# The copy of the first keys without mask rows on ScalarE instead of GpSimd, and a newly drawn plan of all steps

**Profile.** How to read it: one execution, slowest core, us unless ns; L and a number is a source line. 1 busy time by engine, 2 the same in 40 slices (tenths; PEclk the granted TensorE clock), 3 DMA queues, 4 the chain that set the end, 5 groups by cost and what they waited for, 6 DMA issues and landing times.

```text
span 159.1 us, 3470 instructions; the slowest of 8 cores (157.4 to 159.1 us)
## 1 busy us (share of the span) xinstructions
PE 150.1 (94%) x1175; PEld 130.5 (82%) x1175; DVE 125.2 (79%) x425; ACT 82.8 (52%) x162; POOL 28.6 (18%) x83
## 2 busy tenths in 40 slices
PE   5979999999999987879999999999999999999992
PEld 4668999999999974456696796697979999999992
DVE  1377898987669998999987889878758998965563
ACT  4253678421532174397998998794823144322310
POOL 3703480002070049240030030200000020000000
PEclk9996999999999999999999999999999999999999
DMA  5699400000000000000000000000000000010001
GB/s 78 177 318 271 169 2 2 0 4 0 0 0 6 2 0 0 0 4 0 0 2 4 0 0 4 0 0 4 2 0 6 0 0 0 4 33 0 0 4 33
DMA packets 2849, 4.49 MB, mean 28 GB/s; under 512 B 400, under 2 KB 1680, under 8 KB 2832
## 3 DMA queue, kind: packets, MB, share of 16 engines
q1 hardware_dynamic: 2832, 4.27, 9.8%
HBM read 4.01 MB, written 0.26 MB: 27 GB/s over the span
## 4 chain that ended last, share of the span: by engine, by line
PE 78%; DVE 10%; DMA 4%; issue 2%; POOL 2%; ACT 1%; SPq 1%; DVEq 0%
PE bank L1221 20%; PE bank L1166 12%; PE bank L1167 10%; PE bank L1168 10%; PE bank L1279 5%; PE bank L1308 5%; DMA w_raw<-in_experts_dram 4%; DVE mx L1068 3%; PE bank L1291 3%; PE bank L1296 2%; PE bank L1254 2%; PE bank L1322 2%; PE bank L1312 2%; DVE hid L963 2%; PE bank L1292 2%
## 5 line engine op out<-in xcount | busy, mean ns | idle before, releaser
L1166 PE MATMUL bank<-x_hi,w_hi 128*128 128x256 f32 x144 | 45.3, 315 | 0.4 <-DVE hid L963 0.2
L1167 PE MATMUL bank<-x_hi,w_lo 128*128 128x256 f32 x144 | 40.8, 283 | 0.0
L1168 PE MATMUL bank<-x_lo,w_hi 128*128 128x256 f32 x144 | 40.7, 282 | 0.0
L1221 PE MATMUL bank<-w_raw,hid 128*128 128x128 f32 x288 | 38.2, 278 | 0.9 <-DVE hid L963 0.9
L1221 PEld LDWEIGHTS bank<-w_raw,hid 128*128 128x128 f32 x288 | 35.1, 192 | 1.3 <-DVE hid L963 1.2
L714 ACT ACTIVATE act_g<-bank 128x512 f32<-128x512 f32 x27 | 16.2, 598 | 33.0 <-PE bank L1168 25.8
L1068 DVE TENSOR_REDUCE mx<-bank 128x4 f32<-128x512 f32 x48 | 31.0, 681 | 0.7 <-PE bank L1279 0.7
L1166 PEld LDWEIGHTS bank<-x_hi,w_hi 128*128 128x128 f32 x144 | 27.8, 193 | 3.3 <-issue 1.0
L963 DVE TENSOR_TENSOR hid<-act_g,bank 128x512 f32<-128x512 f32 x36 | 24.6, 684 | 7.2 <-PE bank L1168 6.9
L1167 PEld LDWEIGHTS bank<-x_hi,w_lo 128*128 128x128 f32 x144 | 27.9, 194 | 0.0
L1168 PEld LDWEIGHTS bank<-x_lo,w_hi 128*128 128x128 f32 x144 | 27.6, 192 | 0.0
(11 more groups left out here) (144 smaller groups left out, 225.2 us busy)
## 6 DMA issues: line engine op xcount, KB each, us to landing
w_raw<-in_experts_dram SPq DMA_DIRECT2D x8, 384.0 KB, 9.5
x_sb<-in_x_dram SPq DMA_DIRECT2D x2, 128.0 KB, 4.6
w_raw<-in_experts_dram SPq DMA_DIRECT2D x1, 256.0 KB, 5.8
wa_raw<-in_att_w_dram SPq DMA_DIRECT2D x1, 176.0 KB, 9.6
w_raw<-in_experts_dram SPq DMA_DIRECT2D x1, 128.0 KB, 3.3
out_dram<-x_sb SPq DMA_DIRECT2D x1, 128.0 KB, 1.8
out_dram<-x_sb SPq DMA_DIRECT2D x2, 64.0 KB, 1.6
small<-in_small_dram SPq DMA_DIRECT2D x1, 28.0 KB, 3.9
```

Of the source, the lines that this page charges most:

```text
L1166: t_.matmul(o, a_hi, m_hi, start=start, stop=False)
L1167: t_.matmul(o, a_lo, m_hi, start=False, stop=False)
L1168: return t_.matmul(o, a_hi, m_lo, start=False, stop=stop)
L1221: ins = t_.matmul(ps_of("down_proj", c)[:, j * DIM:(j + 1) * DIM], hid[:, c % 3, tokens], w_raw[:, e, 2, h * P:(h + 1) * P], start=h == 0, ...
```

**Timings so far.**

| | before |
|---|---|
| time, median of 3 (us) | 159.73 (159.65 to 159.74) |
| time of the profiled execution (us) | 160.85 |
| its span, slowest core (us) | 159.1 |
| spans of the 8 cores (us) | 157.4 to 159.1 |
| TensorE matmul busy | 150.1 us, 94% |
| VectorE busy | 125.2 us, 79% |
| ScalarE busy | 82.8 us, 52% |
| GpSimd busy | 28.6 us, 18% |
| chain of waits, share of TensorE | 78% |
| chain of waits, shares of VectorE, GpSimd, ScalarE | 10%, 2%, 1% |

**Task.**

```python
x = x + 0.5 * ffn(_layernorm(x))      # 8 experts, best two weighted, and a shared one; 128 -> 256 -> 128
x = x + attention(_layernorm(x))
x = x + 0.5 * ffn(_layernorm(x))

# attention: 16 heads, 4 key heads, head dimension 8, split into two halves of 4
q1, q2 = (q[..., :half], q[..., half:])
k1, k2 = (k[..., :half], k[..., half:])
v1, v2 = (v[..., :half], v[..., half:])
mask = jnp.tril(jnp.ones((seqlen, seqlen), dtype=bool))[None, None]
a1 = _causal_attn(q1, k1, v1, scale, mask)
a2 = _causal_attn(q2, k2, v2, scale, mask)
y = jnp.concatenate([a1 - lp * a2, a1 + lp * a2], axis=-1)
```

**Change tried.** The step `unmask_k`, which makes `kb_open`, goes from the list of GpSimd to that of ScalarE: an activation with the function Copy and `data_rows` as its scale column, where it was a `tensor_scalar` multiply. The scheduler's duration for it is .48 instead of .62. In `make_blocks`, which stays on GpSimd, `data_rows` is written first, ahead of the signal `blocks_made` for which the new step waits. All numbers of `AHEAD` and of `PREFER` (six for each of some 80 kinds of step) are others, so `plan()` gives another order on every engine and other banks. No other step changes what it does.

```diff
-AHEAD = (142.21, -103.24, 15.76, -14.03, 866.63, 310.11)
+AHEAD = (56.27, -25.38, 20.05, -10.6, 270.03, -506.12)
 PREFER = {
...
+    (45.71, 209.61, -49.62, -136.85, 0, -181.01), "up_proj": (0, 79.91, -281.5, -127.89, 149.61, 377.64), "values":
...
-            step(G, "unmask_k", b, half, after=[("place_k", b, half), ("make_blocks",)])
+            step(S, "unmask_k", b, half, after=[("place_k", b, half), ("make_blocks",)])
...
             def make_blocks():
 
+                self_.done(g.memset(data_rows[:], 0.0))
+                for r in range(KVH):
+                    ins = g.memset(data_rows[GRP * r:GRP * r + SPARE, :], 1.0)
+                self_.done(ins)
...
-                self_.done(g.memset(data_rows[:], 0.0))
-                for r in range(KVH):
-                    ins = g.memset(data_rows[GRP * r:GRP * r + SPARE, :], 1.0)
-                self_.done(ins)
...
-            def unmask_k(b, half):
-
-                bank_used(pool, "turn_k", b, half)
-                g.tensor_scalar(kb_open[:, b, half], kb[:, b, half, :, 0:P].bitcast(F32), data_rows[:, 0:1], None,
-                                ALU.mult).then_inc(k_opened, 1)
...
+            def unmask_k(b, half):
+                bank_used(act, "turn_k", b, half)
+                act.wait_ge(blocks_made, 1)
+                s.activation(kb_open[:, b, half], kb[:, b, half, :, 0:P].bitcast(F32), ACT.Copy, scale=data_rows[:, 0:1]).then_inc(k_opened, 1)
```

More of the change, by code:

```diff
@@ new lines @@
+    "add_att": (129.59, 156.6, 15.98, 253.14, 32.02, -13.39), "all_odds": (0, 41.59, 52.62, 108.68, 57.84, -133.95),
+    "balance": (-67.36, -236.95, 60.39, 106.86, 162.49, 10.18), "below_one": (-33.02, 3.38, 47.03, -94.01, 22.29,
+    -59.07), "best_two": (6.08, 2.54, 6.48, -104.73, 9.6, -164.66), "choose": (-5.91, -1.98, 6.6, 75.3, 108.08,
+    -49.11), "clear_v": (10.47, -36.28, 54.24, 2.11, 0, 0), "collect": (-14.44, 399.92, 46.15, 198.26, 72.53, -7.1),
+    "combine": (10.55, 33.14, -64.21, 61.17, 32.05, -17.81), "compare": (-9.59, 0, 3.14, 8.19, 30.16, -42.56),
@@ new lines @@
+    "count": (14.16, 7.95, 66.15, -2.75, 0, 39.58), "denominators": (418.66, -33.81, -68.12, -118.59, -63.74, 7.33),
+    "down_proj": (-231.99, -176.07, 96.41, 29.59, -1510.02, 46.9), "exp": (0, -4.45, -126.15, 87.36, -25.91, -199),
+    "fill_q": (47.88, 79.89, 11.01, 54, -56.72, 0), "gate_max": (21.21, 104.57, 56.31, 0, 261.01, -340.17),
+    "gate_proj": (71.58, 55.34, 424.91, -149.26, 33.64, 168.68), "gate_tanh": (47.55, -38.05, 83.69, -17.01, -46.94,
+    -49.34), "gated_v": (235.41, 252.55, -74.88, -578.6, -72.51, -7.89), "guess": (-125.34, -17.19, -121.6, -34.28,
@@ new lines @@
+    2.44, 38.24), "hidden": (-251.06, 251.95, 28.14, 30.35, 25.52, 47.94), "inverse": (-111.98, 69.66, 39.55, 9.81,
+    55.32, -7.76), "invert_two": (240.35, 23.07, 90.43, -7.51, -30.94, -490.04), "keep_o": (-79.27, -12.77, -114.15,
+    -63.22, 7.08, -305.53), "keep_qkv": (296.17, 19.36, 15.19, 10.03, 60.08, -149.41), "less_max": (-79.57, 1.52,
+    -89.55, -70.71, 35.72, -19.03), "load_table": (32.92, 0, -6.73, 311.11, -93.79, -233.12), "logits": (3.28,
+    -68.6, -3.76, 52.92, 32.64, 60.01), "lower": (0.98, -10.55, 43.22, 96.96, 7.31, -20.25), "make_blocks": (-25.48,
@@ new lines @@
+    3.51, -59.82, 57.98, -74.43, 91.97), "make_gain": (73.47, 16.9, 284.73, 168.44, 16.9, 225.51), "make_ident":
+    (25.72, 292.46, 103.24, -10.04, -64.8, -12.28), "make_lambda": (29.3, 32.9, 25.27, -52.88, -9.5, 190.98),
+    "make_ranks": (-74.62, -89.15, -12.6, -8.59, 0, 15.35), "make_rotary": (41.59, 0, -17.87, -5.85, 93.65, 130.94),
+    "mean_sq": (57.03, 0, 12.29, -31.13, 13.11, 106.15), "mix": (81.83, 0, -35.63, 2.96, -9.4, 126.92), "moments":
+    (19.04, 32.76, 98.87, 67.89, -72.1, -14.99), "newton": (94.46, -29.49, 135.49, -23.82, 9.47, -2.85),
@@ new lines @@
+    "normalise": (5.6, -25.17, 72.51, 68.28, 0, -0.38), "normed": (33.73, 82.93, 64.09, 0, 40.6, 119.21), "odds":
+    (125.06, -38.77, 145.33, -1.64, 29.7, 149.58), "out_proj": (-112.57, 0, 58.75, -62.8, 24.1, -9.14), "place_k":
+    (272.74, 76.14, 5.97, 193.83, 52.56, -56.19), "place_q": (-53.41, -127.37, 29.32, -13.14, 46.02, 7.41),
+    "place_q2": (-22.91, 10.09, -120.77, 241.29, 2.23, -103.54), "place_v": (-79.19, 0, 7.87, 112.52, -34.23,
+    167.26), "power": (168.57, -5.37, -114.42, 221.49, -333.69, 0), "project": (6.47, -1.89, 15.38, 0.79, 28.04,
@@ new lines @@
+    100.28), "raise_two": (2.08, -73.76, 9.03, 46.29, 1.34, -88.25), "rotate": (-17.13, -6.92, -29.09, 77.17, 1.19,
+    51.06), "row_max": (15.49, -112.73, 51.38, -129.04, -172.81, 25.77), "scale_heads": (174.61, 61.14, 63.78,
+    -11.78, 75.82, 82.28), "score_max": (-39.66, 98.33, -342.67, -51.8, -174.33, 0), "scores": (41.65, -24.31,
+    -36.78, 1.63, -139.54, 90.76), "shift": (-71.67, 40.05, 6.57, 44.52, 9.6, -146.12), "shift_hi": (-14.5, -1.94,
+    -6.25, 153.32, 143.94, 0), "silu": (188.87, 20.33, -4.5, 185.57, -33.53, -58.08), "silu_mul": (77.45, -53.38, 0,
@@ new lines @@
+    119.97, -245.24, 164.52), "split_att_hi": (16.91, -35.59, -77.55, 26.89, -352.11, -99.71), "split_att_lo":
+    (115.88, 30.31, 6.76, -25.67, -7.05, 23.73), "split_first_hi": (-239.44, 4.26, -3.28, 141.37, 65.19, -104.99),
+    "split_first_lo": (67.57, 72.38, 28.37, 118.33, 0.94, -15.71), "split_gate_hi": (0, -6.96, -2.45, 118.57, 0,
+    -114.67), "split_gate_lo": (-164.94, 110.36, -1.15, -232.48, 0, 17.42), "split_hi": (-2.82, -32.81, -133.35,
+    0.77, 4.01, -205.35), "split_lo": (235.41, -9.26, 100.53, 0.35, 0, -45.97), "stack": (-108.14, 4.3, 56.5,
@@ new lines @@
+    -23.26, -13.21, -26.43), "stack_hi": (13.38, -3.71, 61.31, -213.23, 13.95, -78.83), "stats": (29.98, 1.73,
+    -38.34, 115.89, -43.51, -0.82), "sum_two": (105.32, 0.41, 42.9, 41.29, -12.49, -12.14), "times_lambda": (-14.7,
+    -106.34, -21.01, -9.13, -32.6, -107.7), "turn_k": (3.13, -0.92, 53.48, 0.9, 117.73, 43.66), "turn_o": (-1.38,
+    -144.61, -10.33, 0.7, 13.24, 144.33), "turn_q": (2.37, 104.49, -349.04, 0.91, -349.93, -12.39), "turn_q2":
+    (-14.66, 12, 65.67, 148.88, 15.2, -32.88), "turn_v": (-111.16, 53.74, -61.72, -43.44, -4.51, 11.77), "turn_x":
@@ new lines @@
+    (-87.14, -65.72, 4.94, 222.63, -221, 216.85), "turn_ya": (-43.99, -35, 74.99, -0.68, 0, 24.19), "unmask_k":
+    (45.71, 209.61, -49.62, -136.85, 0, -181.01), "up_proj": (0, 79.91, -281.5, -127.89, 149.61, 377.64), "values":
+    (116.08, 0, -5.79, 52.87, 54.57, -21.62), "warm_up": (-209.31, 0, -66.02, -689.16, 25.64, 53.01), "weights":
+    (-99.28, 75.11, -20.48, 51.71, -8.06, -17.26), "x_hi": (-57.44, -4.31, 30.78, 7.06, 3.61, -381.13), "x_lo":
+    (62.2, -31.92, 50.75, -54.87, 0.44, 10.98), "ya_hi": (-293.97, -11.22, 42.54, 55.22, 29.5, -229.89), "ya_lo":
@@ L117 @@
+    (34.12, 22, -1.42, 81.78, -43.46, -123.48),
 }
@@ L675, in _ @@
             does = {"make_ident": make_ident, "make_ranks": make_ranks, "make_blocks": make_blocks, "fill_q": fill_q,
-                    "clear_v": clear_v, "unmask_k": unmask_k, "make_rotary": make_rotary, "make_gain": make_gain,
+                    "clear_v": clear_v, "make_rotary": make_rotary, "make_gain": make_gain,
                     "make_lambda": make_lambda, "power": power, "rotate": rotate}
@@ L790, in _ @@
                     "x_hi": x_high,
-                    "gate_tanh": gate_tanh, "silu": silu, "keep_qkv": keep_qkv, "place_v": place_v, "place_k": place_k, "place_q": place_q, "place_q2": place_q2,
+                    "gate_tanh": gate_tanh, "silu": silu, "keep_qkv": keep_qkv, "place_v": place_v, "place_k": place_k, "unmask_k": unmask_k, "place_q": place_q, "place_q2": place_q2,
                     "exp": exp, "keep_o": keep_o, "ya_hi": ya_high}
```

**After the run.** About level: a run takes 0.34% less time than it did.

Over 20 executions of each, the kernel after took 159.47 us (median; 159.19 to 159.84) and the kernel before 159.89 us. The ratio is 0.9966, with a 95% interval of 0.9952 to 0.9979; the medians are 0.42 us apart. The ratios in this document are not the quotients of the medians (here 0.9974). They leave out executions in the chip's slower state, near 175 us, of which three sets have one each; the medians keep them, which moves them by at most 0.04 us.

What follows compares the result with a forecast made beforehand. The prediction took TensorE to bound the kernel, except at the first attention's start, where waits go through GpSimd. It summed -0.95 + 0.6 = -0.35 us, new order zero, from 159.73 to about 159.4 us, range 157.9 to 161.0 us.

Steps and rivals of the forecast that it cites:

- That TensorE idles at the start of the first attention and that GpSimd is in its way there: From 60 to 68 us TensorE lies idle for 1.98 us; the chain of waits goes through GpSimd's 1.57 us copy of keys.
- The gain, forecast as 0.95 us: Start of the first attention: only the first copy lies openly on the chain, shortened by 1571 - 620 = 0.95 us.
- the mechanism that the forecast named only in passing: On GpSimd, the norm behind the copy of the keys no longer queues; no separate size was given.
- The price of the second sequence's copies on ScalarE, forecast as 0.6 us: Where ScalarE has little room (88 to 92 us): two copies, 1.24 us, delay exps; about half, 0.6 us, reaches TensorE.
- The new order, forecast as zero for want of rows: All engines: the new order could add or take as much as the idle time it rearranges; counted zero, wide margin.
- The sum, -0.95 + 0.6 = -0.35 us: Whole kernel: net effect of the move, expected to carry to the end, 159.73 - 0.35, about 159.4 us.
- The strongest way to a slower kernel: During loading: TensorE waits longer, a second 4 us stretch runs at clock 0.65; 1.4 us more, without the gain, 161.1 us.

**Why the prediction was right in its time and wrong in two of its terms.**

The main cause of the 0.42 us is a queue on GpSimd. Before, the input of the power step of the second sequence's norm was ready at 58.76 us, and the step started at 59.66, behind the second copy of the keys; with the copies of the first sequence on ScalarE it started 0.09 us after its input, and the first attention reached its first maximum 0.81 us earlier (6.97 for 7.78 us, counted from the first copy of queries). With those two copies alone moved, in the old order, the kernel took 159.10 us against 159.91. The new order of all steps gave about half of that back.

- **That TensorE idles at the start of the first attention and that GpSimd is in its way there** was right. With nothing changed but the power set ahead of the second copy in GpSimd's list, the kernel took 159.49 us against 159.91.
- **The gain, forecast as 0.95 us because the copy itself becomes shorter** (1571 ns to an estimated 620), was 0.81 us, by the mechanism that the forecast named only in passing. The copy at 59.28 us in the chain of waits was taken for the first of the four; it is the second, and its length counted only through what stood behind it: with the power ahead of it the copy started 1.74 us later, at its full 1.57 us, and the first maximum came 0.43 us earlier. (The rest of the 0.81 us went because the copy then ran beside VectorE's `xn` and stretched it by 0.38 us.) The wait removed is 0.90 - 0.09 = 0.81 us. The copy took 727 ns on ScalarE, not 620.
- **The price of the second sequence's copies on ScalarE, forecast as 0.6 us**, is the step that failed. In the old order it is 1.69 us from the first to the eighth maximum (the kernel with all four moved took 160.80 us), and still 1.22 us with the third copy made as soon as its keys were there (160.74 us against 160.04). In the new order it is nothing on balance: with those two put back on GpSimd the kernel took 159.53 us, ratio 0.9968, and with all four on ScalarE 0.9966. There 0.23 us was lost behind the third copy on ScalarE, and 0.27 us won because the fourth, on GpSimd, had stretched a VectorE maximum from 0.17 to 0.44 us. So no fixed share of the two copies' 1.45 us was passed on: it was 1.69, 1.22 or about 0 us, depending on where they stood and on the lists of the other engines.
- **The new order, forecast as zero for want of rows**, costs 0.44 us by itself between the first and the eighth maximum: with all copies on GpSimd it took 160.64 us against 159.91. (The medians' 0.73 us has 0.3 more, in the slowest core of each execution alone, as the mean span of all cores grew by 0.45 us.) What in it costs this is open. It is also what makes the later copies free: they cost 1.69 us without it. In the old list TensorE came to the scores that read the third copy and waited 1.24 us; in the new one it did other products of queries and keys in that place, and did not wait. That these few steps are the whole reason was read from the lists and the trace, and not tested by moving them alone.
- The sum, -0.95 + 0.6 = -0.35 us, met the measured -0.42 by luck, because the two wrong terms cancelled: the measured stretches give -0.81 for the wait, +0.4 for the order and 0 for the later copies. With only the first sequence's copies on ScalarE, the old order has ratio 0.9935 and the new one 0.9968: that difference was left lying.
- The strongest way to a slower kernel, a longer stretch at a low clock during loading, did not happen: all eight profiled cores after show 1.00 from 12 to 16 us. The 0.65 before was that of one core, core 2, while the seven others had 1.00.

**What to carry to other kernels.**

Where a slow step on a side engine stands in the chain of waits, look first at what waits behind it in the same list: setting one step ahead of another there gave as much here (159.49 us) as the whole change (159.47 us). Price a move and its new schedule apart, by running the old lists with the new engine and the new lists with the old one; here the move in the old order was worth -0.8 us for half of the steps and +1.7 us for the other half, and the schedule +0.4 us. Divide a move by stage: in the old order the same copy was gain where ScalarE had been busy 2.6 of 4 us, and loss where it had been busy 7.5 of 8 us. And look at the time of every core, since the slowest one carries accidents of its own.

**What the runs showed of the hardware.**

- ScalarE's copy of 128x512 with a scale column, SBUF to SBUF, took 724 to 743 ns on core 0 after, more than the exp of the same size out of PSUM (619 ns) and the plain copy out of PSUM to `o_sb` (587 ns).
- A GpSimd instruction slowed a VectorE one: a `tensor_scalar` of 128x128 took 722 ns for 344 with the copy of 1.58 us running beside it, and a maximum of two 128x8 tensors in SBUF 0.44 us for 0.17. The maximum ended 0.86 us before that copy did by its recorded span. Maxima of 128x512 that read PSUM kept their 0.67 to 0.69 us beside the copies.
- An engine takes its list in order, and a ready step waits behind another's work: 0.90 us here. The Trainium skill, page "Trainium Architecture — The Big Picture", section "Inside one NeuronCore", says that each engine has its own instruction stream and that they synchronise only through semaphores; the trace agrees, by the power that started as the copy ended.
- The granted clock of TensorE fell on single cores while the first attention started. Core 6 of the kernel before, after TensorE had been busy 1.16 of 2 us, was granted 0.70, then 0.50 (1.2 GHz), then 0.95 in the three stretches of 2 us from 62 to 68 us; the other cores stayed at 1.00. Its time from the first to the eighth maximum was 41.03 us for 40.32. A mean clock of 0.97 to 0.985 stands in 30 of 432 core readings of the kernel before and in 5 of 88 of the one with all copies on GpSimd in the new order, the two in which the power waited for a copy, and in none of 616 of the others. What brings it about was not tested.
